# Graph network of four residual layers: half of the node map's writes leave layer 0, and more dense jobs come ahead of hop 1's first group

## What was changed

The writes of the node map become a function `map_rows(c)`. In layer 0 it is called at every odd edge macro, for the map's macros 0 to 23. The other 25 macros of the map are written behind layer 0's gathers, ahead of the lookups; the storing of layer 0's corrected rows (`complete(0)`) moves from the lookups into these writes. In hop 1 the weight that spreads the dense jobs goes from 40 to 160 ahead of group 0: 80 of the 98 dense jobs lie ahead of group 0 and the four jobs behind it, where 55 did.

```diff
-        jobs = window_jobs(k, dense[k], 40 if k == 1 else 0)
+        jobs = window_jobs(k, dense[k], 160 if k == 1 else 0)
...
+            def map_rows(c):
+
+                if c >= 4:
+                    pool.wait_ge(mapped[c % 4], 16 * MR * (c // 4))
+                for t in range(MR * c, MR * c + MR):
+                    nc.gpsimd.indirect_dma_start(out=node_map, out_offset=at_row(scat_i, t), in_=row_i[:, t:t + 1],
+                                                 in_offset=None, bounds_check=NODE_ROWS - 1, oob_is_err=False
+                                                 ).then_inc(mapped[c % 4], 16)
...
-                if c >= 4:
-                    pool.wait_ge(mapped[c % 4], 16 * MR * (c // 4))
-                for t in range(MR * c, MR * c + MR):
-                    nc.gpsimd.indirect_dma_start(out=node_map, out_offset=at_row(scat_i, t), in_=row_i[:, t:t + 1],
-                                                 in_offset=None, bounds_check=NODE_ROWS - 1, oob_is_err=False
-                                                 ).then_inc(mapped[c % 4], 16)
+                if c % 2:
+                    map_rows(c // 2)
...
+            for c in range(EDGE_MACROS // 2, EDGE_MACROS):
+                if c == EDGE_MACROS // 2 + 14:
+                    settle(pool, W0)
+                    stored(pool, W0, "xst")
+                    complete(0)
+                map_rows(c)
             for i in range(4):
                 pool.wait_ge(mapped[i], 16 * MR * len(range(i, EDGE_MACROS, 4)))
             for c in range(EDGE_MACROS):
-                if c == 14:
-                    settle(pool, W0)
-                    stored(pool, W0, "xst")
-                    complete(0)
```

## What the kernel has to compute

```python
edge_index = jnp.stack([src, dst])
x = _layernorm(x + _L0_gnn_ref(x, edge_attr_128, src, dst, ...))   # sum over edges of x[src] + edge_attr
x = _layernorm(x + _L1_gnn_ref(x, edge_index, ...))                # two attention hops
x = _layernorm(x + _L2_gnn_ref(x, edge_index, ...))                # two attention hops
x = _layernorm(x + _L3_gnn_ref(x, edge_index, ...))                # one hop, four heads
```

## Baseline

| | before |
|---|---|
| median of 3 runs | 3768.34 us |
| profiled execution, own time | 3769.34 us |
| its span in the profile | 3767.5 us |
| TensorE (PE) busy | 2708.5 us (72%) |
| GpSimd (POOL) busy | 2019.2 us (54%) |
| VectorE (DVE) busy | 2041.1 us (54%) |
| ScalarE (ACT) busy | 1662.6 us (44%) |
| mean granted TensorE clock | 0.885 of full speed |
| chain that ended last | POOL 32%, PE 28%, issue 16%, DVE 13%, ACT 6% |

### Its profile

How to read it: one execution, slowest core, us unless ns; L and a number is a source line. 1 busy time by engine, 2 the same in 40 slices (tenths; PEclk the granted TensorE clock), 3 DMA queues, 4 the chain that set the end, 5 groups by cost and what they waited for, 6 DMA issues and landing times.

```text
span 3767.5 us, 53865 instructions
## 1 busy us (share of the span) xinstructions
PE 2708.5 (72%) x17150; PEld 2246.8 (60%) x17150; DVE 2041.1 (54%) x3760; ACT 1662.6 (44%) x4088; POOL 2019.2 (54%) x1992
## 2 busy tenths in 40 slices
PE   0897777779979999958887688674666666154554
PEld 0776666657757777736666566563666665144444
DVE  2665555545546445536767456874666663242344
ACT  0454444434535555625555366662444453022222
POOL 5577777777777440057520573405753000777775
PEclk9999999989989999979999899996899887566676
DMA  4676666644547554348765587854877652232321
GB/s 43 171 200 155 157 154 160 156 117 142 168 149 216 174 174 150 121 132 262 245 202 180 170 258 230 272 188 141 269 235 230 199 188 90 73 83 78 78 81 35
DMA packets 430021, 614.48 MB, mean 163 GB/s; under 512 B 114418, under 2 KB 178900, under 8 KB 429742
## 3 DMA queue, kind: packets, MB, share of 16 engines
q1 hardware_dynamic: 366254, 508.15, 42.9%
q0 software_dynamic: 63488, 102.89, 13.3%
HBM read 333.10 MB, written 281.22 MB: 163 GB/s over the span
## 4 chain that ended last, share of the span: by engine, by line
POOL 32%; PE 28%; issue 16%; DVE 13%; ACT 6%; DMA 3%; SPq 1%; POOLq 0%; DVEq 0%; ACTq 0%
POOL gat L890 8%; POOL own L819 5%; POOL node_map L827 5%; POOL src_row L873 5%; PE psH L1059 5%; POOL out L900 5%; POOL gat L812 5%; PE psY L1101 3%; PE psT L1041 3%; PE psY L1075 3%; PE psY L1090 3%; DVE ss L1798 3%; PE psY L1078 2%; PE psY L1091 2%; DVE xst L1818 2%
## 5 line engine op out<-in xcount | busy, mean ns | idle before, releaser
L890 POOL DMA_INDIRECT gat<-table_g,src_row x588 | 606.7, 1032 | 351.2 <-issue 175.3
L890 POOL DMA_INDIRECT gat<-table_x,src_row x392 | 401.1, 1023 | 311.7 <-PE psT L1041 188.8
L1798 DVE TENSOR_REDUCE ss<-sq 128x4 f32<-128x512 f32 x441 | 301.3, 683 | 487.7 <-ACT sq L1407 485.0
L1059 PE MATMUL psH<-xT,w 128*128 128x512 f32 x882 | 435.9, 604 | 0.3
L1413 ACT ACTIVATE lnv<-ss,bcol 128x4 f32<-128x4 f32 x441 | 131.1, 297 | 650.0 <-DVE ss L1798 649.2
L1041 PE MATMUL psT<-sel,gat 128*128 128x128 f32 x1960 | 303.2, 304 | 137.2 <-DVE gat L1840 82.2
L1471 ACT ACTIVATE hT<-psH,bcol 128x512 f32<-128x512 f32 x441 | 301.9, 688 | 216.5 <-PE psH L1059 201.3
L1090 PE MATMUL psY<-cen,xT 128*128 128x128 f32 x784 | 209.1, 360 | 229.1 <-DVE xst L1818 229.1
L1041 PEld LDWEIGHTS psT<-sel,gat 128*128 128x128 f32 x1960 | 273.0, 215 | 165.1 <-issue 95.2
L1818 DVE TENSOR_TENSOR xst<-psY,rstd 128x512 f32<-128x512 f32 (+1 forms) x343 | 237.5, 692 | 240.7 <-DMA out<-xst,scat_i 224.8
L1075 PE MATMUL psY<-w2r,hT 128*128 128x132 f32 x2352 | 300.6, 278 | 18.3 <-DVE xst L1818 18.1
(11 more groups left out here) (355 smaller groups left out, 6086.1 us busy)
## 6 DMA issues: line engine op xcount, KB each, us to landing
table_x<-xst SPq DMA_DIRECT2D x441, 264.0 KB
xin<-table_x SPq DMA_DIRECT2D x441, 264.0 KB
table_g<-gst SPq DMA_DIRECT2D x392, 264.0 KB
own<-table_x SPq DMA_DIRECT2D x98, 264.0 KB, 3.5
own<-table_g SPq DMA_DIRECT2D x98, 264.0 KB, 5.0
xin<-in_x SPq DMA_DIRECT2D x97, 256.0 KB
out<-xst SPq DMA_DIRECT2D x97, 256.0 KB
sel<-sel_d SPq DMA_DIRECT2D x245, 64.0 KB
```

The lines of the kernel that those rows point to most:

```text
L890: nc.gpsimd.indirect_dma_start(out=gat[:, gm(c) + u, :], out_offset=None, in_=table[GATHER[k]], in_offset=at_row(src_row, MR * c + u)).the ...
L1059: mm(psH[:, buf(name, "psH", j, "", half), :], W1[layer[kind]][:, half, :], xT[:, buf(name, "xT", j), :], start=True, stop=True).then_inc( ...
L1798: vec.tensor_reduce(ss[:, buf(name, "ss", j), :, :], sq[:, buf(name, "sq", j), :, :], AX.X, ALU.add).then_inc(S["r"], 1)
```

## A guess before measuring

GpSimd's indirect transfers were taken to bound layer 0. Fewer map writes there save 127 us, some 120 net; less the later group and some gaps, 113 us, giving 3655 us, between 3630 and 3695.

## Timing with the edit

Run time went down by 3.2%.

The kernel takes 3645.32 us (median of 4 runs, 3642.39 to 3648.64) against 3768.19 us for the kernel before (median of 4 runs on the same chip): a ratio of 0.9679, 95% interval 0.9664 to 0.9693, faster by 123 us. The profiled execution has a span of 3642.5 us, against 3767.5 us.

A forecast was written before the change was run, and what follows sets the result against it.

The forecast's parts named there:

- GpSimd bounds layer 0; halving the map writes takes some 120 us from it, all of which shortens the layer: Layer 0: GpSimd goes from 15.6 to about 13 us a macro, still above TensorE's 11.6; some 120 us net.
- The 25 groups of writes that come behind layer 0 bring the first group back to where it was, up to 10 us later: Ahead of the lookups: 100 transfers, 139 us; hop 1's first group is ready about as late, up to 10 us later.
- 25 dense jobs of 4.8 us fill the time that layer 0 set free: Hop 1 ahead of its first group: 80 dense jobs instead of 55; the 25 added take TensorE 120 us.
- Less the later group and some gaps from fewer dense jobs among the posts, 113 us: Hop 1: the stretch behind the first group gets about 120 us shorter; later group and gaps leave 113 us of gain.
- Nothing after hop 1 changes: Behind hop 1: the rest of the kernel stays as it was, so the 113 us reach the end.
- The strongest way to a slower end: layer 0 does not get shorter because of the four own buffers: Layer 0: TensorE can't follow faster gathers; 139 us land ahead of the lookups, mostly covered; about 3787 us, slower given 0.03.

## Looking back

### Why the prediction was right

The main cause, in one sentence: GpSimd issues 100 writes of the node map fewer in layer 0, so that TensorE comes to hop 1 119 us earlier, and 25 more dense jobs ahead of hop 1's first group let it work in that time instead of standing for a group whose start GpSimd's whole sum of work (gathers, map writes, lookups) fixes. With the map writes moved alone TensorE stood 152.65 us in front of that group and the kernel took 3772.28 us, no less than before; with the dense jobs moved alone it took 3734.35 us; with both, 3645.32 us.

All six kernels, by TensorE's timeline in the profiled execution (us; "standing" is TensorE's idle time just before the first group's turn; without a figure it did not wait there for the group's rows; "time" is the median of the runs; "late writes" are the 25 groups of map writes behind layer 0, and the kernel without them leaves half of the map as it was first filled, so that only its time is of use):

| kernel | hop 1 starts | first group's turn | standing | hop 1 ends | hop 1 takes | time |
|---|---|---|---|---|---|---|
| before | 853.62 | 1118.66 | 21.95 | 1601.34 | 747.7 | 3768 |
| whole change | 734.66 | 1126.95 | 29.09 | 1482.67 | 748.0 | 3645.32 |
| map writes moved alone | 727.47 | 1121.80 | 152.65 | 1605.00 | 877.5 | 3772.28 |
| dense jobs moved alone | 856.32 | 1219.3 | - | 1573.07 | 716.8 | 3734.35 |
| whole change, late writes left out | 728.78 | 1091.7 | - | 1445.53 | 716.8 | 3616.81 |
| whole change, a quarter of the map in layer 0 | 704.84 | 1125.84 | 57.83 | 1482.35 | 777.5 | 3646.78 |

Four things stand in it. Wherever all the map is written and TensorE waits for the group, the group's turn comes between 1118.66 and 1126.95 us, however the writes are placed. Hop 1 without standing takes 716.8 us; with it, the standing and 2 to 3 us more where 80 dense jobs lie ahead of the group, 8 to 9 us more where 55 do. From the end of hop 1 to the end of the span it is 2160 to 2169 us in all six. And three kernels have the same code in layer 0 (the whole change, the map writes moved alone, the late writes left out), yet hop 1 starts at 727.47 to 734.66 us in them: single timelines differ by up to 7 us there.

The steps of the prediction:

- *GpSimd bounds layer 0; halving the map writes takes some 120 us from it, all of which shortens the layer.* Right. GpSimd issued its last gather of own rows at 691.9 us instead of 813.8, 121.9 us earlier, and hop 1 started 119 us earlier. GpSimd's own chain was the bound throughout, for it waited on TensorE only before 125 us; for TensorE it was the bound in the last part only: up to about 500 us TensorE ran at 97 to 98%, catching up, and only then did GpSimd set its pace again (TensorE 86% busy between 600 and 700 us).
- *The 25 groups of writes that come behind layer 0 bring the first group back to where it was, up to 10 us later.* Right: 8.3 us later, and 3.1 us later with the map writes moved alone. Leaving those writes out took the wait away and 28.5 us off the time (3616.81 us), which shows that this chain holds the group.
- *25 dense jobs of 4.8 us fill the time that layer 0 set free.* Right. With the map moved in both, TensorE was through its dense jobs 363.2 us after the start of hop 1 with 80 jobs ahead (1126.95 - 29.09 - 734.66), and 241.7 us after it with 55 (1121.80 - 152.65 - 727.47): 121.5 us for 25 jobs, 4.86 us each.
- *Less the later group and some gaps from fewer dense jobs among the posts, 113 us.* The term that was mis-sized, at 7 us below the 120 us. The later group did cost its 8.3 us, but the stretch from the first group's turn to the end of hop 1, where the 25 jobs are missing, got 127.0 us shorter (482.7 to 355.7 us), not 120 less some gaps; so hop 1's end came 118.7 us earlier. The other kernels agree: that stretch took 483.2 us with the map writes moved alone, and 353.8 to 356.5 us in the other three with 80 jobs ahead. TensorE was 98% busy between 1300 and 1400 us (97% before), so no gaps opened. Why a job costs 5.1 us among the posts and 4.86 us ahead of them no run shows.
- *Nothing after hop 1 changes.* In code it does not. The profiled executions still differ by 6 us more behind hop 1. They lie in hop 4: between the stores of corrected rows that close hops 3 and 4 went 642.4 us before (2567.96 to 3210.37) and 636.0 us after (2449.55 to 3085.52). With the same code there, the other four kernels took 636.7 to 644.9 us for it. So these 6 us are not put down to the change; what sets that spread stays open.
- *The strongest way to a slower end: layer 0 does not get shorter because of the four own buffers.* It did not come: in all of layer 0 GpSimd waited 37.0 us for a free own buffer on two occasions (35.38 and 1.60), where it had waited 27.1 us before. What did leave the time where it was is another thing, a shorter layer with nothing to fill it: with the map writes moved alone hop 1 started 126 us earlier and the kernel took 3772.28 us.

The prediction was 3655 us, a gain of 113 us. By the two profiled executions the gain was 125.0 us: 5.7 us of the difference are the mis-sized term and 6.3 us lie behind hop 1, and that second part is luck, within hop 4's spread. By the medians the gain was 123 us.

### What to carry to other kernels

When an in-order engine must do a fixed sum of work before a later stage can open, moving parts of that work about leaves the opening where it is (here within 8.3 us in four kernels); what can be gained is what the other engine gets done before it. So an earlier end of one stage is worth only as much as there is independent work to put into the gap, and the two have to be changed together: here the parts gave +4 and -34 us alone, and -123 us together. Going on in the same direction gave nothing while that work stayed the same: a quarter of the map in layer 0 ended the layer 30 us earlier and left the time as it was. Whether still more dense jobs ahead would turn those 30 us into time, no run tried.

### What the runs showed of the hardware that was not expected

The map writes, each a scatter of 128 four-byte values, kept the DMA engines busy out of all proportion to their bytes. While GpSimd issued them back to back behind layer 0 (780 to 820 us), the mean DMA share was 0.95 at 169 GB/s; during the lookups (940 to 980 us), with TensorE doing the same 268 or 269 matmul instructions in 40 us, it was 0.52 at 170 GB/s. With the late writes left out, GpSimd does lookups between 780 and 820 us too, and the share there was 0.51. The time does not show in the queue of GpSimd's own transfers, which held the engines for 2.3% (1.9% in the lookups): it is the packets of the plain transfers in the other queue, 3556 and 3580 of them, that took 92.0% against 50.0% of the engines' time. What makes them slower beside the scatters no run shows. TensorE lost nothing by it, but the writes landed late: in the kernel with the change GpSimd stood 6.35 us for the last of them before its first lookup, where the lookups' own landings cost it 2.10 us before the first gather.

Standing cost little clock. TensorE ran at 1.00 (2.4 GHz) until it stood in front of the first group; from 1101 us on its granted clock was 0.50 (1.2 GHz), with the change it was still 0.50 when the group's turn came at 1126.95 us, and it was 1.00 again from 1131 us on. Beyond the 29.09 us of standing, hop 1 took only 2.2 us more than in the kernels without standing.
